# The order of scores, maxima and values in TensorE's stream of the second attention

### What is the reference?

```python
q = split(x @ Wq.T + bq); k = split(x @ Wk.T + bk); v = split(x @ Wv.T + bv)
q_stp = q @ Wqs.T + bqs
cross_kv = jnp.cross(k @ Wks.T + bks, v @ Wvs.T + bvs, axis=-1)
scores = (jnp.einsum('bhqd,bhkd->bhqk', q, k)
          + jnp.einsum('bhqc,bhkc->bhqk', q_stp, cross_kv)) * temp
attn = jax.nn.softmax(scores, axis=-1)
out = jnp.einsum('bhqk,bhkd->bhqd', attn, v)
```

### What was edited?

In the second attention both halves now issue scores and then one pair of maxima; the values come behind the second pair. `turns` (a small transpose of the maxima of a whole unit, once in 16 granules) stays on the same granule.

```diff
                         scores(u, g)
-                        if l == 1 and half == 0:
+                        if l == 1:
                             maxima(q)
-                            turns(q)
-                            maxima(q + 1)
-                        elif l == 1:
                             turns(q)
                         elif not both:
                             turns(q)
 ...
                         if half == 1:
                             if j:
                                 values(u, j - 1)
```

### What does the profiler show before the change?

The page is one execution under the profiler, slowest core; times in us unless marked ns, Lnnn a source line. Parts: engine busy times, 40 slices in busy tenths (PEclk is TensorE's granted clock), DMA queues, the critical chain, the costliest instruction groups (busy, mean ns, idle before and its releaser), DMA issues.

```text
span 1341.8 us, 20414 instructions
## 1 busy us (share of the span) xinstructions
PE 1155.1 (86%) x6774; PEld 612.7 (46%) x6774; DVE 1059.7 (79%) x2048; ACT 872.2 (65%) x1558; POOL 293.5 (22%) x402
## 2 busy tenths in 40 slices
PE   6598888894888986858888888889998999999997
PEld 3222232232567752311111111113777777787876
DVE  7688888846889859399899999894887787777786
ACT  6366666663312222718888888887776787887885
POOL 5445100013001010320000000221133333333323
PEclk9699999997799988959999999999998999999999
DMA  5111111102000000010101111000102212121120
GB/s 155 40 29 36 36 33 35 31 7 65 1 0 0 0 1 0 14 37 19 29 21 32 23 27 27 23 6 6 64 1 75 53 33 64 33 44 52 32 72 24
DMA packets 61377, 42.92 MB, mean 32 GB/s; under 512 B 41079, under 2 KB 50426, under 8 KB 59098
## 3 DMA queue, kind: packets, MB, share of 16 engines
q1 hardware_dynamic: 61274, 41.63, 12.5%
HBM read 23.83 MB, written 1.18 MB: 19 GB/s over the span
## 4 chain that ended last, share of the span: by engine, by line
PE 54%; DVE 19%; ACT 13%; issue 10%; DMA 1%; SPq 1%; POOL 0%; DVEq 0%; ACTq 0%; POOLq 0%
PE PS L672 15%; PE PS L646 6%; ACT PB L1214 6%; PE PS L868 5%; PE PS L1002 4%; PE PS L1004 4%; PE PS L1003 4%; PE PS L621 4%; DVE HML L1926 3%; ACT HMH L1419 2%; ACT XH L1416 2%; DVE X L1739 2%; DVE NMA L1583 2%; PE PS L860 1%; PE PS L569 1%
## 5 line engine op out<-in xcount | busy, mean ns | idle before, releaser
L1214 ACT ACTIVATE PB<-PS 128x512 f32<-128x512 f32 x476 | 258.3, 594 | 50.5 <-PE PS L646 37.7
L1926 DVE TENSOR_TENSOR HML<-XH,HMH 128x512 fp32r<-128x512 f32 x256 | 198.6, 791 | 80.6 <-ACT HMH L1419 77.9
L672 PE MATMUL PS<-PB,VA 128*32 128x512 f32 (+3 forms) x1792 | 253.2, 563 | 0.0
L1416 ACT ACTIVATE XH<-PS,B 128x512 f32<-128x512 f32 x256 | 182.5, 713 | 40.0 <-PE PS L1004 38.2
L1219 ACT ACTIVATE PB<-PS 128x1024 f32<-128x1024 f32 (+1 forms) x192 | 149.7, 813 | 86.1 <-PE PS L656 84.6
L1419 ACT ACTIVATE HMH<-PS,B 128x512 fp32r<-128x512 f32 x256 | 183.9, 718 | 0.0
L1568 DVE TENSOR_REDUCE NMA<-PS 128x2 f32<-128x1024 f32 x128 | 156.9, 1225 | 31.7 <-PE PS L615 29.4
L1568 DVE TENSOR_REDUCE NMB<-PS 128x2 f32<-128x1024 f32 x128 | 155.7, 1216 | 0.0
L2276 POOL TENSOR_TENSOR hT<-hT,HX 128x512 f32<-128x512 f32 x64 | 96.7, 1510 | 268.8 <-DVE HX L1935 268.7
L1580 DVE CUSTOM_DVE_ANT_0 HX<-PS,CAUSAL 128x128 f32<-128x128 f32 (+3 forms) x256 | 115.5, 488 | 30.5 <-PE PS L621 28.5
L646 PE MATMUL PS<-QT,KT 64*128 64x512 bf16 x476 | 94.0, 387 | 48.3 <-ACT PB L1214 48.3
(11 more groups left out here) (299 smaller groups left out, 1818.9 us busy)
## 6 DMA issues: line engine op xcount, KB each, us to landing
PB<-chosen SPq DMA_DIRECT2D x16, 1024.0 KB, 4.8
KT<-KP SPq DMA_DIRECT2D x192, 32.0 KB, 2.0
QT<-QP SPq DMA_DIRECT2D x192, 32.0 KB, 2.0
hT<-OT SPq DMA_DIRECT2D x64, 32.0 KB
X<-in_L_attn_x SPq DMA_DIRECT2D x2, 512.0 KB, 5.0
CSV<-in_rope SPq DMA_DIRECT2D x1, 1024.0 KB, 7.6
QT<-ZERO SPq DMA_DIRECT2D x32, 32.0 KB, 2.0
QT<-NMT SPq DMA_DIRECT2D x64, 6.0 KB
```

Source lines behind the costliest of these rows:

```text
L672: last = mm(PS[c0:c0 + 32, 6 + l, q0:512], VA[:, v0:v0 + 32], PB[:, 2 * (j % 2) + half, a, q0:512], start=j == 0, stop=j == (3 if l == 0 a ...
L1214: A(PB[:, 2 * (j % 2) + half, a, :], PS[:, single_at["s", n, a] % 3, :], ACT.Exp).then_inc(s["exp_done1"], 1)
L1416: A(HMF[:, f, :], PS[:, 2 + f, :], ACT.Gelu_apprx_tanh, bias=B1[:, e, f:f + 1])
L1926: V.tensor_tensor(HML[:, at, :], HMF[:, f, :], HMH[:, at, :].bitcast(F32), ALU.subtract).then_inc(s["g_lo"], 1)
```

### How long did it take before?

| | |
|---|---|
| median of 3 runs | 1338.8 us (1336.19 to 1343.15) |
| the profiled execution's own time | 1343.55 us |
| its span | 1341.8 us |
| TensorE matmul busy | 1155.1 us (86%) |
| VectorE busy | 1059.7 us (79%) |
| ScalarE busy | 872.2 us (65%) |
| GpSimd busy | 293.5 us (22%) |
| mean granted TensorE clock | 0.947 |

### Did it help?

Change in run time: +1.9%.

The changed kernel takes 1363.3 us, median of 4 runs (1362.86 to 1366.64), against 1337.8 us for the kernel before in the same set of runs: a ratio of 1.0189 with a 95% interval of 1.0162 to 1.0217. It is slower by about 25 us, inside the predicted range and within 2 us of the predicted 1362 us. So close a hit is partly luck: executions of the kernel before alone lie some 10 us apart.

A forecast was written before the change was run, and what follows sets the result against it. It took a loop through TensorE and ScalarE's exponential, no engine alone, to bound the second attention: 1338.8 + 26 (119 turns x 0.22) - 3 = 1362 us, 8 times in 10 between 1350 and 1375 us.

The forecast's parts named there:

- the loop: Second attention: scores of half 0, exponential freeing a bank, scores of half 1, values, next scores; 2.54 us a turn.
- new term: Second pair of maxima, moved behind the scores of half 1, adds 0.22 us a turn: 2.54 becomes 2.76 us.
- 3 us given back: Once in eight turns ScalarE's larger gap should swallow some 0.2 us of its copies of result and maxima, 3 us in all.
- the count of turns: Second attention: 238 of 256 granules run in this form, 119 turns, each lengthened by 0.22 us.
- The way to the other side: Second pair's waits for VectorE reach the chain; without them the kernel falls to 1321 us; faster by over 0.5%: 0.07.
- bound of 2.48 us a turn: Second attention if VectorE runs without a gap: a turn falls from mean 2.63 to 2.48 us, just over VectorE's own time.

### Why was the prediction right?

The prediction named the loop, its new term and its size, and the runs bear out each. A side term, of 3 us given back, was wrong, and the count of turns was three too high.

**What bounds the stretch.** It said that in the second attention no engine is the limit alone, but a loop: scores of the first half, the exponential that frees a PSUM bank, scores of the second half, values, and the next scores. The chain of waits shows this loop before and behind the change, 2.55 and 2.76 us a turn (one key tile, both query halves). With VectorE's reductions cut from 1226 to 693 ns in the changed order, the stretch from the first to the last exponential of the loop stayed at 338.4 us (338.2 uncut). In the old order, where VectorE was fuller, no run cut the reductions. There the trace itself decides: a turn that has both pairs and their two reductions takes 2.55 us, and the turns at the end of the stretch that have none take 2.54. The prediction had VectorE busy for 2.45 us of the old turn, the sum of two durations. The trace has 2.37, from 663.12 to 665.49 us, as the second reduction starts 1.15 us behind the first and so overlaps its end; the conclusion is the same.

**What the change does to it.** It said that both pairs of maxima had run inside TensorE's wait for the exponential, and that the second one now stands behind that wait, in a part without slack. This is the main cause of the measured 25 us: one pair of matmuls of maxima, 0.22 us of TensorE's streaming, entered the loop in 116 of its 119 turns, and the stretch grew by 24.2 us (314.0 to 338.2). With both pairs put ahead of the first scores, so that two are in the loop, the turn was 2.98 us, the same step again, and the stretch 363.1 us. With the second pair moved behind the values the turn was still 2.76 us, so it is not the delay of the values that costs, but any place behind the exponential. With this pair's matmuls cut to half their columns the stretch fell by 12.3 us in the changed order, and by nothing (314.2 us) in the order before, where the pair sits inside the wait.

**The size.** The prediction took 0.22 us for a pair, from the distance between the starts of the scores and of the pair behind them, and not the 0.38 us that the timeline gives as a matmul's duration. The chain gave 0.22. The 0.39 or 0.38 us is the latency of a matmul; behind one another, pairs cost the 0.22 by which their starts are apart. The Trainium skill, in "TensorE: Matmul & The Clock Gate", section "Step-by-step: what each phase is for", says that the drain of one matmul overlaps the fill of the next, so that in a stream each costs about its columns and only a single one shows its whole latency. The traces here agree, with the two matmuls of a pair counted once, as they start together on the two halves of the rows: 0.22 us for a pair of 512 columns, 0.11 for one of 256, and 0.38 from start to end.

**The 3 us given back.** It took off 3 us, because ScalarE's larger gap should swallow part of the copies that come once in eight turns. That step failed. From one such place in the chain to the next the kernel before took 20.99 us (664.17 to 685.16) and the changed one 22.71 (660.96 to 683.67): 1.72 more, which is eight times 0.215. Nothing was swallowed: the two copies add 0.6 us to the eight turns in both orders.

Without that term the sum would be 119 x 0.215 = 25.6 us, and the stretch grew by 24.2. Two things that the prediction did not have make the difference. The maxima run twelve turns ahead and end three turns before the stretch does, so that 116 turns have them; the other three take 2.54 us in both kernels. That is 0.6 us. And the first two turns together took 7.08 us before and 6.78 behind: 0.3 us less, where one more pair in each would have made it 0.43 more. That is 0.7 us. In the old order VectorE, still behind with the maxima made ahead of the loop, stood in the chain there (to 599.16 us). So 26 - 3 = 23 us came close to the 24.2 of the stretch in part by luck: 3 us were taken off for a reason that did not hold, and the 1.4 us by which the loss fell short of 25.6 have two reasons that it did not name.

**The way to the other side.** It named a path to 1321 us: that taking turns would spare the second pair's waits for VectorE, 32.3 us. These waits did vanish, to 0.1 us, and the time did not fall, as they had ended before the exponential did. Its bound of 2.48 us a turn was also too high for VectorE alone: with nothing else to wait for, ahead of the loop, VectorE starts a reduction every 1.13 us, which makes 2.26 for two.

### What carries over to other kernels?

In a stream that runs in order, look for the place where the engine waits on the path that sets the end, and put independent work there; every piece that fitted into that wait was free here (a turn of 2.55 us with two pairs and of 2.54 with none), and the same piece behind it cost its full streaming time in each turn (0.22 us, and 0.11 at half the columns). A neat alternation is no aim of its own: here it emptied a useful wait (0.32 to 0.62 us) to fill a place that had none. Judge a wait by whether it ends last: one of 32 us was taken away and nothing was gained, and cost the piece moved by the distance between starts, not by its listed duration.

### What did the runs show of the hardware that was not expected?

The executions of one kernel differ by some 10 us, and much of this arises between the two attentions, in code that no run here changed. In the windows from 440 to 560 us, of the changed kernel and of the same with the reductions at half width (length of the window, busy us and instructions of each engine, then granted clock, DMA share, GB/s), TensorE is busy for the same time at different clocks:

```profile
core 0: us, PE busy (x) PEld busy (x) DVE busy (x) ACT busy (x) POOL busy (x), PEclk, DMA share, GB/s
440.00:560.00 120.00, 98.92 (x348) 60.65 (x347) 81.45 (x251) 43.81 (x98) 14.46 (x12) 0.89 0.00 1
440.00:560.00 120.00, 98.86 (x358) 59.49 (x358) 82.91 (x253) 46.01 (x103) 15.37 (x13) 0.91 0.01 2
```

The first reduction of the second attention starts at 571.3 us in the first and at 567.5 in the second. In the kernel before this window ran at 0.89 and the reductions began at 571.7; with the second pair at half width in the old order it ran at 0.94 and they began at 564.5. These 7.2 us are most of the 9.3 between the two profiled executions (1343.55 and 1334.27 us), and the medians of the two kernels are the same. The shift goes with the granted clock; that the clock alone makes it was not tested. Whoever compares where a stretch starts in two executions must first subtract such a shift, or it is taken for the effect of an edit.

In the head, ahead of the loop, where the first 24 pairs of maxima are made, TensorE is held to the 1.2 GHz level, 0.50. In the changed kernel it is busy for 10.13 us of the window from 580 to 598, and VectorE for 17.97:

```profile
580.00:598.00 18.00, 10.13 (x35) 1.92 (x35) 17.97 (x18) 1.97 (x3) 1.20 (x5) 0.50 0.13 30
598.00:620.00 22.00, 17.27 (x115) 3.33 (x117) 18.87 (x17) 16.14 (x32) 1.20 (x5) 0.87 0.08 18
```

The loop starts at 597.6 us there, and the clock reaches the 2.4 GHz level inside the second window. With the reductions at half width the head ran at 0.50 too; the loop starts at 589.1, and the window from 598 is all at the full level:

```profile
580.00:589.00 9.00, 3.94 (x17) 0.78 (x15) 4.07 (x7) 1.55 (x2) 0.34 (x2) 0.50 0.16 37
598.00:620.00 22.00, 16.59 (x125) 3.25 (x121) 10.70 (x17) 17.29 (x34) 1.19 (x5) 1.00 0.09 19
```

So the clock rose behind the start of the loop in both, and not because VectorE was faster in the head. A kernel in which VectorE is not the limit of the loop can still gain from a faster VectorE in the head that runs before it: 4.7 us here (26.3 to 21.6), of a stretch that no term of the prediction named. There the head no longer ended with VectorE: TensorE waited 4.7 us for a DMA, the one that brings the turned maxima of the first unit, ahead of the first scores.
